# A new order of the work in the first and last units of an attention

**Profiler page.** One profiled execution on the slowest core, in us unless ns is written; L12 is line 12 of the kernel. 1 busy time (PEld: TensorE's weight loads), 2 busy tenths in 40 slices (PEclk: granted clock), 3 DMA queues, 4 the chain that ended last, 5 costly groups with the idle time before them and its releaser, 6 DMA issues.

```text
span 1197.4 us, 16082 instructions
## 1 busy us (share of the span) xinstructions
PE 1131.1 (94%) x5356; PEld 843.9 (70%) x5356; DVE 859.2 (72%) x1542; ACT 691.0 (58%) x856; POOL 306.2 (26%) x221
## 2 busy tenths in 40 slices
PE   6899999999999999999999999999999989968757
PEld 4677777777777777777777777777777667745546
DVE  5677766676777777777766666777777756788878
ACT  3555556656565655555556666555556555556745
POOL 5334343222111111111111122112111124524531
PEclk9999999999999999999999999999999999988989
DMA  6000000000000000000000000000000000000001
GB/s 170 15 26 23 10 1 1 1 1 0 0 0 0 0 0 0 0 0 0 0 0 0 0 0 0 0 0 1 1 1 1 1 1 1 1 1 1 1 0 36
DMA packets 8974, 8.75 MB, mean 7 GB/s; under 512 B 3011, under 2 KB 7686, under 8 KB 8838
## 3 DMA queue, kind: packets, MB, share of 16 engines
q1 hardware_dynamic: 4758, 6.40, 1.8%
q10 hardware_dynamic: 4176, 1.84, 0.6%
HBM read 7.19 MB, written 1.05 MB: 7 GB/s over the span
## 4 chain that ended last, share of the span: by engine, by line
PE 82%; DVE 12%; issue 2%; ACT 2%; DMA 1%; POOL 1%; DVEq 0%; ACTq 0%; POOLq 0%
PE ps L1266 22%; PE ps L1268 21%; PE ps L1267 21%; PE ps L1294 10%; PE ps L1539 2%; DVE max_part L917 2%; DVE gmax L1157 1%; DVE gsum L1164 1%; DVE p_lo L932 1%; DVE x_centred L878 1%; PE ps L1273 1%; DMA ctxT<-in_ctxT_dram 1%; DVE tile_stats L859 1%; PE ps L1300 1%; PE ps L1567 1%
## 5 line engine op out<-in xcount | busy, mean ns | idle before, releaser
L597 ACT ACTIVATE p_hi<-ps 128x1024 fp32r<-128x1024 f32 x256 | 262.8, 1026 | 363.0 <-PE ps L1268 363.0
L917 DVE TENSOR_REDUCE max_part<-ps 128x1 f32<-128x512 f32 x512 | 337.5, 685 | 89.5 <-PE ps L1294 89.4
L492 POOL TENSOR_TENSOR p_lo<-p_full,p_hi 128x1024 fp32r<-128x1024 f32 x64 | 152.0, 2396 | 602.3 <-ACT p_full L603 602.3
L603 ACT ACTIVATE p_full<-ps 128x1024 f32<-128x1024 f32 x256 | 261.0, 1019 | 0.0
L932 DVE TENSOR_TENSOR p_lo<-p_full,p_hi 128x1024 fp32r<-128x1024 f32 x192 | 234.1, 1220 | 1.1
L1294 PE MATMUL ps<-ctxT_hi,q_hi 96*128 96x512 f32 x512 | 208.0, 417 | 3.5 <-DVE max_part L917 3.1
L1266 PE MATMUL ps<-q_hi,ctxT_hi 100*128 100x512 f32 x512 | 206.0, 402 | 0.9 <-DVE q_hi L927 0.9
L1266 PE MATMUL ps<-p_hi,ctx_hi 128*97 128x512 f32 x512 | 204.7, 400 | 0.8 <-DVE p_lo L932 0.5
L1268 PE MATMUL ps<-q_hi,ctxT_lo 100*128 100x512 f32 x512 | 202.5, 396 | 0.0
L1267 PE MATMUL ps<-q_lo,ctxT_hi 100*128 100x512 f32 x512 | 202.0, 395 | 0.0
L1268 PE MATMUL ps<-p_hi,ctx_lo 128*97 128x512 f32 x512 | 201.5, 394 | 0.0
(11 more groups left out here) (249 smaller groups left out, 1262.5 us busy)
## 6 DMA issues: line engine op xcount, KB each, us to landing
weight_stage<-in_w_dram SPq DMA_DIRECT2D x3, 576.0 KB, 3.4
x_tok<-in_x_dram ACTq DMA_DIRECT2D x4, 256.0 KB, 6.2
out_dram<-x_tok SPq DMA_DIRECT2D x4, 256.0 KB, 2.4
ctx_k<-in_ctx_dram ACTq DMA_DIRECT2D x1, 768.0 KB, 15.0
ctxT<-in_ctxT_dram SPq DMA_DIRECT2D x1, 768.0 KB, 9.5
wq0T<-in_wq_dram SPq DMA_DIRECT2D x1, 512.0 KB, 3.8
wo<-in_wo_dram SPq DMA_DIRECT2D x1, 512.0 KB, 11.3
wk0T<-in_wk_dram SPq DMA_DIRECT2D x1, 384.0 KB, 5.2
```

What stands on the lines that cost most here:

```text
L492: pool.tensor_tensor(p_lo[:, j % 4, :], p_f[:, j % 2, :], f32(p_hi[:, j % 4, :]), ALU.subtract).then_inc(pl_pool_done, 1)
L597: nc.scalar.activation(p_hi[:, j % 4, :], src, ACT.Exp, scale=SCORE0).then_inc(ph_done, 1)
L603: nc.scalar.activation(p_f[:, j % 2, :], src, ACT.Exp, scale=SCORE0).then_inc(pf_done, 1)
L917: nc.vector.reduce_max(mx_part[:, k // NC, k % NC:k % NC + 1], ps[:, max_bank(k, first), :], axis=AX).then_inc(mx_read, 1)
```

**Timings so far.**

| What | Value |
|---|---|
| Time, median of 3 runs | 1194.38 us (1192.91 to 1196.98) |
| Time of the profiled execution | 1199.13 us |
| Its span, first to last instruction | 1197.4 us |
| Busy: PE, VectorE, ScalarE, GpSimd | 1131.1, 859.2, 691.0, 306.2 us |
| Chain that ended last, by engine | PE 82%, VectorE 12% |
| Mean granted TensorE clock | 0.981 of full speed |

**Reference program.**

```python
# second layer: 16 heads of 8 features; 4 blocks of 512 tokens, 64 context rows for each 64 tokens
q = (x @ Wq + bq).reshape(B, N, NUM_HEADS, HEAD_DIM)
k = (y @ Wk + bk).reshape(B, M, NUM_HEADS, HEAD_DIM)
v = (y @ Wv + bv).reshape(B, M, NUM_HEADS, HEAD_DIM)
...
attn = jax.nn.softmax(scores, axis=-1)
out = jnp.einsum('bhnm,bmhd->bnhd', attn, v).reshape(B, N, IMAGE_DIM)
h = jax.nn.relu(out @ W1 + b1)
return h @ W2 + b2
# whole program
x = x + _L0_xattn_ref(_layernorm(x), ctx_768, ...)
x = x + _L0_ffn_ref(_layernorm(x), ...)
x = x + _L1_xattn_ref(_layernorm(x), ctx_768, ...)
x = x + _L1_ffn_ref(_layernorm(x), ...)     # ternary linear layers with a gelu between
```

**Patch.** On PE, the scores of unit 1 move from the second step of the loop ahead of the second query projection in the first step; the third key projection and a turn of the layer norm (chunk 2) change places, and with them two PSUM banks; the third query and fourth key projections go behind the turns of unit 0. At the end, the hidden product of chunk 1 is split into its halves, and what follows it moves behind the last turns and values. ScalarE's and VectorE's lists are put in an order that goes with it, and on VectorE the low parts of the last layer norm are spread between its other steps.

```diff
-        K_BANK = (7, 6, 4, 7)
+        K_BANK = (7, 6, 6, 7)
...
-                return (7, 4, 6, 6)[n]        # ln_bank, k == 3
+                return (7, 4, 4, 6)[n]
...
-            def mlp_relu(n):                  # ScalarE; mlp_low and mlp_hidden get parts alike
-                for m in range(2):
+            def mlp_relu(n, parts=(0, 1)):
+                for m in parts:
...
+                if u == 1:                    # ScalarE's loop
+                    ln_high(3, 2)
                 if u in (1, 2):
                     k1_out(2, u - 1)
-                if u == 1:
-                    ln_high(3, 2)
...
-                if u == NU + 1:
-                    mlp_relu(1)
-                    mlp_out(0)
-                if u == NU + 2:
-                    mlp_relu(2)
-                    mlp_out(1)
+            mlp_relu(1, (0,))
             pick_even(NU // 2 - 1)
             o1_high(NC - 1)
+            mlp_relu(1, (1,))
+            mlp_out(0)
+            mlp_relu(2)
+            mlp_out(1)
             mlp_relu(3)
...
             for u in range(NU + U1_LAG):      # VectorE's loop
-                if u == 2:
-                    ln_low(3, 2)
-                if u == 3:
-                    ln_scale(3, 3)
-                if u == 7:
+                if u == 0:
+                    ln_low(3, 1)
+                if u == 8:
                     ln_low(3, 3)
                 if u < NU:
                     soft1(u)
-                if u == 0:
-                    ln_low(3, 1)
-                if u == 1:
-                    add_back(0, NC - 1, 6 + (NC - 1) % 2)
+                if u == 2:
+                    ln_low(3, 2)
+                if u >= U1_LAG + 3 and (u - U1_LAG - 3) % 2 == 0:
+                    pick_odd((u - U1_LAG - 3) // 2)
                 if 1 <= u <= NU:
                     sums1(u - 1)
-                if u >= U1_LAG + 3 and (u - U1_LAG - 3) % 2 == 0:
-                    pick_odd((u - U1_LAG - 3) // 2)
-
-                if u >= NU:
-                    mlp_low(u - NU)
+                if u == 2:
+                    add_back(0, NC - 1, 6 + (NC - 1) % 2)
+                if u == 4:
+                    ln_scale(3, 3)
+
+            mlp_low(0)
+            mlp_low(1, (0,))
             pick_odd(NU // 2 - 1)
+            mlp_low(1, (1,))
             add_back(1, 0, 2)
-            mlp_low(3)
+            mlp_low(2)
             add_back(1, 1, 3)
             ln_scale(4, 0)
+            mlp_low(3)
             add_back(1, 2, 2)
             ln_scale(4, 1)
             add_back(1, 3, 3)
+            ln_low(4, 0)
             ln_scale(4, 2)
+            ln_low(4, 1)
+            ln_low(4, 2)
             ln_scale(4, 3)
-            for n in range(NC):
-                ln_low(4, n)
+            ln_low(4, 3)
...
             for u in range(NU + U1_LAG + 1):  # PE's loop
-                if 1 <= u < NU:
+                if u == 0:
+                    scores1(1)
+                    project1(1)
+                if 2 <= u < NU:
                     scores1(u)
-                if u == 0:
-                    pe.wait_ge(a_done, U - 1)
-                    project1(1)
+                if u == 1:
+                    pe.wait_ge(ln_lo, 2 * NC + 2)
+                    ln_turn(3, 2)
+                    pe.wait_ge(k_masked, 2 * HP)
                     project_keys(2)
-                if u == 1:
+                if u == 2:
                     turn_back(Y_copied, NC - 1, 6 + (NC - 1) % 2)
-                    pe.wait_ge(k_masked, 2 * HP)
-                    ln_turn(3, 2)
                 if u == 3:
-                    project1(2)
-                    pe.wait_ge(x_ready, NC)
-                    project_keys(3)
-                    pe.wait_ge(k_masked, 3 * HP)
+                    pe.wait_ge(ln_lo, 2 * NC + 3)
+                    pe.wait_ge(q1_copied, 2)
                 for v in turned_units(u):
                     ...
+                if u == 3:
+                    pe.wait_ge(k_masked, 3 * HP)
+                    project1(2)
+                    pe.wait_ge(x_ready, NC)
+                    project_keys(3)
...
                 if u == NU:
                     mlp_hidden(0)
-                if u == NU + 1:
-                    mlp_hidden(1)
-                    mlp_y(0)
                 if u == NU + 2:
-                    mlp_hidden(2)
-                    mlp_y(1)
-                    mlp_back(0)
+                    mlp_hidden(1, (0,))
                 for v in values_units(u):
                     ...
+            mlp_hidden(1, (1,))
+            mlp_y(0)
+            mlp_hidden(2)
+            mlp_back(0)
+            mlp_y(1)
             mlp_hidden(3)
+            mlp_back(1)
             mlp_y(2)
-            mlp_back(1)
+            mlp_back(2)
             mlp_y(3)
-            mlp_back(2)
+            ln_turn(4, 0)
             mlp_back(3)
-            for n in range(NC):
+            for n in range(1, NC):
                 ln_turn(4, n)
```

More of the change, by code:

```diff
@@ L1172, in pick_odd, with mlp_low @@
                 nc.vector.scalar_tensor_tensor(ot, o1_heads(s)[:, 1], mask2[:, 1:2], ot, ALU.mult, ALU.add).then_inc(oT_done, 1)
-            def mlp_low(n):
-                for m in range(2):
+            def mlp_low(n, parts=(0, 1)):
+                for m in parts:
                     low(rh_done, rl_done, 2 * n + m)
             for u in range(NU + U1_LAG):
-                if u == 2:
-                    ln_low(3, 2)
-                if u == 3:
-                    ln_scale(3, 3)
-                if u == 7:
+                if u == 0:
+                    ln_low(3, 1)
+                if u == 8:
                     ln_low(3, 3)
@@ L1632, in values1, with mlp_hidden @@
                 last.then_inc(o1_done, 1)
-            def mlp_hidden(n):
+            def mlp_hidden(n, parts=(0, 1)):
                 pe.wait_ge(ol_done, n + 1)
```

**Predicted.** The prediction took VectorE's work plus its idle time, not PE, as the bound. Its terms, 3.3 + 5.5 + 0.7 = 9.5 us off 1194.4, gave about 1185 us, range 1179 to 1192.

**Effect.** Run time stayed within half a per cent, down by 0.17%.

The changed kernel takes 1192.02 us (median; 1190.97 to 1197.49), the kernel before, on the same chip, 1194.38 us. The ratio is 0.9983, with a 95% interval of 0.9975 to 0.9992: faster by 2.4 us by the medians, where 9.5 us were forecast.

What follows compares the result with a forecast made beforehand.

Steps and rivals of the forecast that it cites:

- the stage is VectorE's work plus its waits: From about 1052 us on: time ends with VectorE's work plus idle time; the change removes waits, adding almost no work.
- the 4.21 us before unit 1: At the start: VectorE's 4.21 us without work before unit 1's row maximum closes once its scores move ahead on PE.
- about 1 us would come back before unit 2: At the start: about 1 us returns as a wait for unit 2's scores, behind a turn and the key projection.
- about 3.3 us of the start's 4.21 us: At the start: the gain kept from the closed gap before unit 1, about 3.3 us.
- the 6.2 us forecast: At the end: 5.5 us of VectorE idle time removed, plus 0.7 us for the layer norm's low parts.
- half of some 11 us of VectorE's idle time: At the end: half of VectorE's about 11 us idle around the feed-forward counted as removed, 5.5 us.
- The term for the low parts: In the last layer norm: low parts moved into its waits gain about 0.7 us more.
- The way to the other side that was named: At the end: delayed products pile up on ScalarE, VectorE waits; tail loses all plus 3 us, 1197 us; slower 0.05.

Runs made afterwards that it cites:

- The first part of the change alone: The kernel before, with only the changed order in the first units and the two PSUM banks: 1193.29 us, ratio 0.9992.
- the end alone: The changed kernel with the first units put back as before, leaving only the part around the last units: 1190.87 us, ratio 0.9970.
- All six kernels: The kernel before, the changed kernel, and the four experiments: root moved later, first units only, last units only, last scaling first; 1188.50 to 1194.57 us.

**Why the prediction missed: the start gave its gain back at an engine it had not looked at, and the end kept most of its waits.**

The forecast was 9.5 us and the medians show 2.4, so 7.1 us are missing. The main cause, the largest that a run shows, is one instruction on GpSimd, off everything that the change names: moved back by itself, it gave 3.5 us. The other is the end, which alone gained 3.6 us where 6.2 were forecast. The remaining 1 us is not placed.

GpSimd's list has the inverse root for chunk 3 of the layer norm ahead of this attention, 1.01 us long, ahead of the scaling of unit 0's probabilities. The change moved the statistics that the root waits for behind the sums of unit 1 on VectorE. GpSimd had stood idle for 16.53 us when they came, while the first probabilities had been ready for 8.35 us (1053.30 to 1061.65); behind their scaling stood the turns, two projections and unit 4's scores, and VectorE waited 5.42 us there. With that root moved behind unit 1's scaling, and nothing else, the time fell from 1192.02 to 1188.50 us (ratio to the kernel before 0.9940, 0.9922 to 0.9957, against 0.9983, 0.9975 to 0.9992), and the wait was gone.

The Trainium skill, on the page "PSUM — Partial Sum Buffer", section "Engine vs sequencer instructions", calls the queues of ScalarE, VectorE and GpSimd strict FIFO. The trace agrees: the ready scaling stood 8.35 us behind a root that was not ready.

Step by step:

- That the stage is VectorE's work plus its waits was right. Its busy time is nearly the same (859.2 and 858.0 us), and what waits went or came is what the time shows.
- That the 4.21 us before unit 1 would close was right: its maximum came 4.74 us sooner. That about 1 us would come back before unit 2 was about right too: 0.73 us.
- That about 3.3 us of the start's 4.21 us remain as gain is the first step that failed (its own terms, 4.21 less 1, give 3.2). The first part of the change alone measured 1193.29 us, a ratio of 0.9992 with an interval that reaches over 1 (0.9978 to 1.0006), and VectorE's idle time up to unit 4's maximum grew, from 5.31 to 6.81 us in the whole change; of the 4.74 us that unit 1 came sooner, 0.7 us were left at the last row sum (74.99 us from unit 0's scores, 75.69 before). The prediction looked at the next unit's scores and not at what the moved addition and its statistics feed. With the root moved, that idle time is 2.90 us, and the start is worth 2.4 us on top of the end (1190.87 us with the end alone, 1188.50 with both).
- For the end the mechanism was right and the size was off, the second step that failed. Of the 6.2 us forecast (5.5 of idle time and 0.7 for the low parts), the end alone measured 3.6 us (ratio 0.9970, 0.9960 to 0.9981). That half of some 11 us of VectorE's idle time would go was a guess, not a reading: from the last row sum to the last chunk's scaling 11.46 us of it became 9.43. The waits for the hidden product's high parts fell by 6.4 us there (9.1 to 2.7), but waits of 2.4 us more came at the picks, 1.2 at a low part and 1.1 at the tokens' addition.
- The term for the low parts had the wrong sign. They were to fill waits, and two of them stood ahead of the last chunk's scaling, the step that the first ternary products wait for, and held it back 2.5 us. With the scaling put first the kernel took 1190.88 us against 1192.02, but the two intervals overlap, so the sign rests on the traces. Nor does the ternary stage get shorter by having low parts done early: from the last scaling to the end it takes 35.95 us before and 35.93 us after; VectorE is busy 1.8 us less in it (30.73 and 28.96 us) and idle 1.75 us more.
- The way to the other side that was named, a pile-up on ScalarE and VectorE that gives the whole end back, did not come. A part of it did: VectorE waits 3.4 us for ScalarE at the last pick but one, where its waits at picks were 1.0 us in all before.

One thing stays open: the parts do not add up. The start alone is 1.3 us and the end alone 3.7 us under the kernel before by the medians, and both together 2.4 us. The intervals allow for most of this. In the traces the disagreement lies ahead of the last row sum, which comes 1.8 us sooner with the start alone, 1.1 with the end alone and 0.7 with both; from there to the last scaling the end alone and both take the same 32.60 us. No run tells why.

**What to carry to other kernels.**

When an operation moves on one engine, follow its result to every other engine's list, and see what stands behind the instruction that waits for it: a short one off the path can hold the path when its input comes later. A wait that is taken away ahead of a fixed list moves to the next thing in that list which was early enough before; look at several units, and not only at the next one. Work put into a gap ahead of the step that ends the chain must itself be ready there; otherwise the gap grows.

**What the runs showed of the hardware.**

One short operation of VectorE took as long as one of GpSimd's that ran beside it. In the changed kernel the four scalings of chunk 3 began at 1073.63 us and took 2.66 us, while four like them take 1.11 us elsewhere; GpSimd's scaling of 1.90 us began at 1073.80 us. By the tile's view (shortest, median and longest of one, in ns) a single one took the difference:

```profile
L877 DVE TENSOR_SCALAR x_centred<-x_tok,mean_var,row_scale x4: 255/338/1978, 1073.6 to 1076.0; 128x128 f32<-128x128 f32 x4
```

All six kernels show it, with a longest of 1974 to 1978 ns. The Trainium skill, on the page "SBUF — State Buffer", section "SBUF: two separate sides", says that the port pair that VectorE and GpSimd share is an exclusive lock, held for a whole instruction. These numbers agree with it. But beside GpSimd's root of 1.01 us, from 1148.65 us, each of the four scalings from 1148.91 us took only 342 to 348 ns, so that not every operation of GpSimd's held VectorE up here; no run took this apart.

Behind the stall PE ran at the lower clock. In the changed kernel PE had no work for 8.06 us before it could turn unit 0, and from that turn to unit 4's scores the granted clock was 0.50, the lower of the two levels, 1.2 GHz. With the root moved it had waited 1.46 us before the same turn, and the clock in the same stretch was 1.00, which is 2.4 GHz:

```profile
1063.70:1068.56 4.86, 4.86 (x14) 3.07 (x14) 0.66 (x2) 3.48 (x5) 3.57 (x2) 0.50 0.00 0
...
1061.79:1065.19 3.40, 2.85 (x14) 1.72 (x14) 3.26 (x13) 2.57 (x5) 1.90 (x1) 1.00 0.00 0
```

The same fourteen matmuls took 4.86 us there (1063.70 to 1068.56) and 3.40 us here (1061.79 to 1065.19): the wait at GpSimd was paid with another 1.5 us, an estimate from these two rows, at the lower clock.
